# Sorted routed experts: splitting the weights on two engines and turning rows two units ahead

**Trace summary.** The page is one execution under the profiler, slowest core; times in us unless marked ns, Lnnn a source line. Parts: engine busy times, 40 slices in busy tenths (PEclk is TensorE's granted clock), DMA queues, the critical chain, the costliest instruction groups (busy, mean ns, idle before and its releaser), DMA issues. The chain is left out here.

```text
span 1523.8 us, 20591 instructions
## 1 busy us (share of the span) xinstructions
PE 1312.7 (86%) x6142; PEld 919.6 (60%) x6142; DVE 1134.9 (74%) x2447; ACT 1019.9 (67%) x2052; POOL 427.4 (28%) x423
## 2 busy tenths in 40 slices
PE   7825982889999999999999999999999998858981
PEld 5624772456666666665665666666666565646771
DVE  6914664778889789798798888978969877645663
ACT  4714761367787777867868778787786786555770
POOL 4641555530220212203203113022120300271553
PEclk8957997779999999999999999999999999789996
DMA  8535652110101101101011010110110101125543
GB/s 301 197 116 190 227 174 65 28 31 17 39 14 41 36 14 41 31 17 46 9 39 43 9 39 18 37 40 11 42 35 12 41 12 67 40 71 189 194 158 92
DMA packets 81518, 107.45 MB, mean 71 GB/s; under 512 B 24217, under 2 KB 65875, under 8 KB 73970
## 3 DMA queue, kind: packets, MB, share of 16 engines
q1 hardware_dynamic: 75520, 97.69, 21.8%
q0 software_dynamic: 5888, 8.46, 1.7%
HBM read 62.63 MB, written 27.74 MB: 59 GB/s over the span
## 5 line engine op out<-in xcount | busy, mean ns | idle before, releaser
L1181 DVE TENSOR_TENSOR w_hi<-hbuf,w_hi 128x512 fp32r<-128x512 f32 (+3 forms) x640 | 418.7, 655 | 99.1 <-ACT w_hi L825 57.2
L823 ACT ACTIVATE hbuf<-bank 128x512 f32<-128x512 f32 (+3 forms) x640 | 343.4, 537 | 209.9 <-PE bank L1483 100.0
L825 ACT ACTIVATE w_hi<-bank 128x512 fp32r<-128x512 f32 (+3 forms) x640 | 340.9, 533 | 0.0
L1118 DVE TENSOR_REDUCE max_part<-bank 128x1 f32<-128x512 f32 x384 | 260.9, 683 | 23.8 <-PE bank L1435 20.7
L644 POOL DMA_INDIRECT y_parts<-xn,row_u x120 | 117.1, 976 | 137.0 <-DVE xn L951 108.9
L1115 DVE CUSTOM_DVE_ANT_0 bank<-bank,mask_qk 128x128 f32<-128x128 f32 (+3 forms) x256 | 125.2, 492 | 32.6 <-PE bank L1435 32.1
L685 POOL TENSOR_TENSOR k_cross_B<-qk_stage,k_rows_B 64x512 fp32r<-64x512 f32 x32 | 42.1, 1316 | 376.8 <-ACT k_rows_B L774 376.7
L1505 PE MATMUL bank<-w_hi,w_lo 128*65 128x512 f32 (+1 forms) x320 | 127.5, 398 | 17.2 <-DVE w_hi L1181 16.1
L1435 PE MATMUL bank<-w_lo,w_hi 65*128 65x512 f32 (+2 forms) x320 | 139.3, 451 | 1.5 <-DVE max_part L1118 1.0
L1482 PE MATMUL bank<-w_hi,w_lo 67*128 67x512 f32 (+1 forms) x320 | 125.3, 392 | 10.2 <-ACT w_hi L825 6.4
L757 ACT ACTIVATE hbuf<-bank,bias_cols 128x512 f32<-128x512 f32 x120 | 84.1, 701 | 74.7 <-issue 66.0
(11 more groups left out here) (216 smaller groups left out, 2781.5 us busy)
## 6 DMA issues: line engine op xcount, KB each, us to landing
w_hi<-w_split SPq DMA_DIRECT2D x17, 1024.0 KB
w_lo<-w_split SPq DMA_DIRECT2D x15, 1024.0 KB, 4.8
xnT<-x_sorted SPq DMA_DIRECT2D x30, 258.0 KB, 5.1
w_split<-split SPq DMA_DIRECT2D x6, 1024.0 KB, 7.8
qk_stage<-in_L_ffn_W SPq DMA_DIRECT2D x16, 256.0 KB, 5.8
qk_stage<-y_parts SPq DMA_DIRECT2D x16, 256.0 KB, 4.8
xnT_lo<-w_lo SPq DMA_DIRECT2D x8, 512.0 KB, 4.9
xnT_hi<-w_hi SPq DMA_DIRECT2D x8, 512.0 KB, 6.5
```

Of the source, the lines that this page charges most:

```text
L823: act.activation(prob[:, n % 2, 0:width], bank[n % 2][:, 0:width], ACT.Exp, scale=SCALE)
L825: act.activation(prob_hi[:, n % 4, 0:width], bank[n % 2][:, 0:width], ACT.Exp, scale=SCALE)\
L1118: dve.reduce_max(max_part[:, i, part:part + 1], src, axis=AX.X).then_inc(mx_read, 1)
L1181: dve.tensor_tensor(prob_lo[:, n % 2, 0:width], prob[:, n % 2, 0:width], prob_hi[:, n % 4, 0:width].bitcast(F32), ALU.subtract).then_inc(p ...
```

**Old kernel.**

| what | before |
| --- | --- |
| time, median of 3 | 1525.85 us |
| profiled execution | 1525.76 us, span 1523.8 us |
| busy: TensorE, VectorE, ScalarE, GpSimd | 86%, 74%, 67%, 28% of the span |
| first stage: first turn of routed rows; unit 8's first layer | 103.61 us; 108.73 us |
| second stage: first turn of routed rows; unit 8's first layer | 1373.25 us; 1378.40 us |
| second stage: last second-layer matmul; GpSimd's last scatter instruction | starts at 1491.93 us; starts at 1505.35 us |

**Reference program.**

```python
xf = layernorm(x)
sh = gelu(einsum('td,sdh->sth', xf, sW1) + sb1); shared = (einsum('sth,shd->std', sh, sW2) + sb2).mean(0)   # 2 shared experts
vals, idx = top_k(xf @ rW + rb, 2); w = softmax(vals)                                                       # 8 routed, 2 chosen
y = einsum('eth,ehd->etd', gelu(einsum('td,edh->eth', xf, W1) + b1), W2) + b2                                # hidden width 512
x = x + 0.5 * (shared + sum over the two chosen experts of w * y)
```

**Change tried.**

- VectorE also makes the rest of the second-layer weights of all eight routed experts (`w2_lo`, 128x512), which GpSimd made before, partly between its scatters. The units after which weights are split move by one.
- The routing matmuls come one unit earlier, and the first row places are computed before the rests of unit 0's hidden values.
- SyncE loads the weights of the first two routed units ahead of its wait for the row scatter, then the rows of the first three; for later units it issues weights and then rows, as before. TensorE waits for a unit's weights itself.
- Rows are turned two units ahead in place of one, and a unit's result is turned back right after a later unit's first layer.
- VectorE copies results to a ring of four buffers in place of two, in the middle of its work on the hidden values.

```diff
-    SPLIT_AT = [0, 1, 2, 3, 5, 7, 8, 9]
-    LOW_AFTER = {6: S + 2, 10: S + 3, 18: S + 4, 28: S + 5}
+    Y_RING = 4
+    SPLIT_AT = [1, 2, 3, 4, 6, 7, 8, 9]
...
             def load_units(f):
                 sp.wait_ge(placed, 3 * f + 3)
-                sp.wait_ge(x_scattered, 16 * TOP * TILES * (f + 1))
                 if f == 0:
                     sp.wait_ge(b_saved, 16)
-                for i in range(ROUTED):
-                    load_unit(f, i)
-                    e = S + EARLY + i - 2
-                    if f == 0 and i >= 2 and e < ALL:
+                for i in range(2):
+                    load_weights(f, i)
+                if f == 0:
+                    for e in range(S + 4, S + 6):
                         save_split(e)
+                sp.wait_ge(x_scattered, 16 * TOP * TILES * (f + 1))
+                for i in range(XS):
+                    load_rows(f, i)
+                for i in range(2, ROUTED):
+                    load_weights(f, i)
+                    if i >= XS:
+                        load_rows(f, i)
+                    if f == 0 and 3 <= i < 5:
+                        save_split(S + 3 + i)
...
-                        if f == 0 and k * TILES + a + 1 in LOW_AFTER:
-                            lo_w2(LOW_AFTER[k * TILES + a + 1])
...
-            for e in range(S, S + 2):
-                lo_w2(e)
             scatter_x(0)
             second_choice(0)
-            for e in range(S + E - 2, ALL):
-                lo_w2(e)
...
                 dve.tensor_tensor(lo, w1_raw(e), hi.bitcast(F32), ALU.subtract).then_inc(w1_lo_routed, 1)
+                dve.wait_ge(w2_hi_routed, e - S + 1)
+                dve.tensor_tensor(w2_lo, w2_raw(e), w2_hi.bitcast(F32), ALU.subtract).then_inc(w2_lo_routed, 1)
...
-                for u in range(NU + 2):
-                    if u < NU:
-                        first_layer(u)
-                    if u == ROUTE_AT:
+                for u in range(SHARED):
+                    first_layer(u)
+                    if u == 0:
                         route()
-                    if SHARED <= u + 1 < NU:
-                        turn_rows(u + 1 - SHARED)
+                    else:
+                        second_layer(u - 1)
                     for g in RETURN_AT.get(u, []):
                         return_shared(g)
-                    if 1 <= u < NU + 1:
+                second_layer(SHARED - 1)
+                return_shared(GROUPS - 1)
+                turn_rows(0)
+                turn_rows(1)
+                for u in range(SHARED, NU):
+                    first_layer(u)
+                    if u - 2 >= SHARED:
+                        turn_output(u - 2 - SHARED)
+                    if u + 2 < NU:
+                        turn_rows(u + 2 - SHARED)
+                    if u > SHARED:
                         second_layer(u - 1)
-                    if SHARED <= u - 2 < NU:
-                        turn_output(u - 2 - SHARED)
+                turn_output(ROUTED - 2)
+                second_layer(NU - 1)
+                turn_output(ROUTED - 1)
```

More of the change, by code:

```diff
@@ L94, in macaron_kernel @@
     SLOTS = 4
-    ROUTE_AT = 1
     SHARE_AT = NU - 6
@@ L99, in macaron_kernel @@
     FILL = ROUTED * GQ * ROW // FILLS
-    RETURN_AT = {4: [0], 6: [1], 8: [2], 10: [3]}
+    RETURN_AT = {4: [0], 5: [1], 7: [2]}
+    Y_RING = 4
     EARLY = 4
-    SPLIT_AT = [0, 1, 2, 3, 5, 7, 8, 9]
-    LOW_AFTER = {6: S + 2, 10: S + 3, 18: S + 4, 28: S + 5}
+    SPLIT_AT = [1, 2, 3, 4, 6, 7, 8, 9]
     def slot_of(u):
@@ L263, in macaron_kernel @@
         xs = [xnT[:, i * GQ * ROW:(i + 1) * GQ * ROW].rearrange("p (a c) -> p a c", c=ROW) for i in range(XS)]
-        y_tok = [xn[:, i * GQ:(i + 1) * GQ, :] for i in range(2)]
+        y_tok = [xn[:, i * GQ:(i + 1) * GQ, :] for i in range(Y_RING)]
         y_back = w_all
@@ L293, in macaron_kernel @@
         w2_hi_ready, w2_lo_ready = sem("w2_hi_ready"), sem("w2_lo_ready")
-        w1_lo_routed, w2_hi_routed = sem("w1_lo_routed"), sem("w2_hi_routed")
+        w2_hi_routed, w1_lo_routed, w2_lo_routed = sem("w2_hi_routed"), sem("w1_lo_routed"), sem("w2_lo_routed")
         w_saved = [sem(f"w_saved_{e}") for e in range(ALL)]
@@ L302, in macaron_kernel @@
         y_tok_mm, y_tok_copied = sem("y_tok_mm"), sem("y_tok_copied")
-        y_scattered = [sem(f"y_scattered_{i}") for i in range(2)]
+        y_scattered = [sem(f"y_scattered_{i}") for i in range(Y_RING)]
         y_back_loaded = [sem(f"y_back_loaded_{g}") for g in range(GROUPS)]
@@ L333, in split_after, with wait_split @@
             return [S + e for e in range(E) if SPLIT_AT[e] == u]
-        def wait_w1_lo(engine, e):
+        def wait_split(engine, e):
             if e < S:
                 engine.wait_ge(w1_lo_ready, e + 1)
+                engine.wait_ge(w2_lo_ready, e + 1)
             else:
                 engine.wait_ge(w1_lo_routed, e - S + 1)
+                engine.wait_ge(w2_lo_routed, e - S + 1)
         def scatters_of(f, i):
-            return 16 * GQ * (f * sum(j % 2 == i % 2 for j in range(ROUTED)) + i // 2 + 1)
+            return 16 * GQ * (f * sum(j % Y_RING == i % Y_RING for j in range(ROUTED)) + i // Y_RING + 1)
         def loads_of(f, u):
@@ L373, in load_raw @@
                 if e >= RAW:
-                    wait_w1_lo(sp, e - RAW)
-                    sp.wait_ge(w2_lo_ready, e - RAW + 1)
+                    wait_split(sp, e - RAW)
                 sp.dma_start(w1_raw(e), sW1[e] if e < S else W1[e - S]).then_inc(w1_loaded[e], 16)
@@ L380, in save_split @@
             def save_split(e):
-                wait_w1_lo(sp, e)
-                sp.wait_ge(w2_lo_ready, e + 1)
+                wait_split(sp, e)
                 sp.dma_start(w_split[e], split_at(e).bitcast(F32)).then_inc(w_saved[e], 16)
@@ L387, in load_shared, with load_weights @@
                     sp.dma_start(slots[e].bitcast(F32), w_split[e]).then_inc(slot_loaded[e], 16)
-            def load_unit(f, i):
+            def load_weights(f, i):
                 u = SHARED + i
@@ L404, in load_unit, with load_rows @@
                   .then_inc(slot_loaded[slot], 16)
+            def load_rows(f, i):
                 if f * ROUTED + i >= XS:
@@ L413, in load_units @@
                 sp.wait_ge(placed, 3 * f + 3)
-                sp.wait_ge(x_scattered, 16 * TOP * TILES * (f + 1))
                 if f == 0:
                     sp.wait_ge(b_saved, 16)
-                for i in range(ROUTED):
-                    load_unit(f, i)
-                    e = S + EARLY + i - 2
-                    if f == 0 and i >= 2 and e < ALL:
+                for i in range(2):
+                    load_weights(f, i)
+                if f == 0:
+                    for e in range(S + 4, S + 6):
                         save_split(e)
+                sp.wait_ge(x_scattered, 16 * TOP * TILES * (f + 1))
[7 more added lines that the diff above has]
+                        save_split(S + 3 + i)
             def load_back(f):
-                for i in range(ROUTED - 2, ROUTED):
-                    sp.wait_ge(y_scattered[i % 2], scatters_of(f, i))
+                for i in range(ROUTED - Y_RING, ROUTED):
+                    sp.wait_ge(y_scattered[i % Y_RING], scatters_of(f, i))
                 for g in range(GROUPS):
@@ L619, in lo_w2 @@
             def lo_w2(e):
[L620 to L623, removed]
+                pool.wait_ge(w2_hi_ready, e + 1)
                 _, _, hi, lo = parts(split_at(e))
@@ L644, in scatter_y @@
                     pool.indirect_dma_start(y_parts, bass.IndirectOffsetOnAxis(row_u[:, i, a:a + 1], 0),
-                                            y_tok[i % 2][:, a, :], None, bounds_check=TOP * T - 1, oob_is_err=False)\
-                        .then_inc(y_scattered[i % 2], 16)
+                                            y_tok[i % Y_RING][:, a, :], None, bounds_check=TOP * T - 1, oob_is_err=False)\
+                        .then_inc(y_scattered[i % Y_RING], 16)
             rstd(0, 0)
@@ L749, in ffn @@
                 for u in range(NU):
-                    if u < NU:
[L751 to L762, removed]
-                    if SHARED <= u + 1 < NU:
-                        round_rows(u + 1 - SHARED)
+                    n = f * NU + u
+                    act.wait_ge(y_mm, n - 2 + 1 + CR_Y)
+                    for ht in range(HT):
+                        bias = b1T[:, u % S, ht:ht + 1] if u < SHARED else bias_cols[:, slot_of(u), ht:ht + 1]
+                        act.wait_ge(h_mm, n * HT + ht + 1)
+                        act.wait_ge(h_split, n * HT + ht - 2 * HT + 1 + CR_HS)
+                        act.activation(hbuf[:, u % 2 * HT + ht, :], bank[ht][:], ACT.Gelu, bias=bias)
+                        act.activation(h_hi[u % 2][:, ht, :], bank[ht][:], ACT.Gelu, bias=bias)\
+                           .then_inc(gelu_done, 1)
+                    if f == 0:
+                        for e in split_after(u):
+                            round_w1(e)
+                    if u == SHARED - 1:
```

(47 more changed lines are left out.)

**Estimate beforehand.** TensorE's waits for late-issued rows, and half-pace matmuls after them, were to bound the routed units. First stage +8, second +41: 1526 + 49 = 1575 us, shaded to 1572 us, range 1545 to 1592 us; slower 0.90.

**After the run.** The edit cost 3.9% of the run time.

The changed kernel takes 1584.99 us, the median of 4 runs (1582.38 to 1589.72), against 1525.57 us of the kernel before in the same runs: a ratio of 1.0393, with a 95% interval of 1.0367 to 1.0419. It is slower by some 59 us. The profiled execution has a span of 1580.6 us, 56.8 us more than before.

What follows compares the result with a forecast made beforehand.

Steps and rivals of the forecast that it cites:

- Loop: Routed units, both stages: TensorE waits about 4.5 us for rows in each of 11 units; 58 us more per stage.
- the other way: Whole kernel: transfers land early enough to keep the clock up, the loop costs 2 us a unit, 1515 us; faster 0.07.
- Clock: Turn and second layer after each wait: matmuls run at half pace, 0.63 us long, stretching both to about 5 us.
- The unit: Routed unit: 7.7 + 5 = 12.6 us, 5.3 us more than the 7.25 us before.
- The row the size was taken from: Profile row of the kernel before: matmuls 0.63 us long behind a 6.52 us wait, used for the 5 us term.
- Gains ahead of the loop: Before unit 8: first-stage scattering ends some 19 us sooner; unit 8 starts about 23 us sooner there, 6 in the second.
- The shorter tail: End of each stage: the larger ring shortens the tail by about 6 us.
- Sum: First stage 58 - 23 - 15 - 6, about 6 less on other gaps: +8; second 58 - 6 - 6, small gains: +41.
- the other gaps: First stage: about 6 us less on gaps other than those named, part of its +8.
- The step from 1575 to 1572 us: Whole kernel: the summed 1526 + 49 = 1575 us was shaded to a forecast of 1572 us.

**Why the prediction was right.**

The main cause of the slowdown is a closed loop: in each of 11 routed units of each stage TensorE waits about 4.3 us for rows that SyncE does not issue until the previous second layer's result has been taken out, because in SyncE's order they stand behind weights that wait for that take-out; and after each wait its matmuls run at a lower clock for a while. With only the order of issue changed, so that a unit's rows go out ahead of the previous unit's weights, the same kernel took 1438.06 us in place of 1584.99 us. The forecast was 1572 us, between 1545 and 1592 us; 1584.99 us was measured.

- **Loop.** The prediction said that turning rows two units ahead would put the turn between the first layer of unit u and the second layer of u-1, while the rows for it are issued only after u-2 is taken out: a wait of about 4.5 us in 11 units. Right: the trace has waits of 4.1 to 4.3 us in most of these units, after 2.5 us from take-out to issue (163.87 to 166.39) and 4.8 us from there to the turn (171.16). A line of the Trainium skill fits here (DMA: Bandwidth & Descriptors, "Rules for kernel authors"): issue the DMA early, compute, and wait late. The runs agree with the word early: with the rows' issue moved ahead of the wait their landing still took 5.0 us by the page of the profile, and TensorE showed no wait for them from 100 to 180 us.
- **What in the queue's order cost most.** With the rows left behind the same wait for the take-out, but issued before the unit's 1 MB of weights, the kernel took 1463.24 us. Issue came 1.7 us sooner in the unit read, the landing fell from 4.8 to 3.0 us, and the clock was 1.00 from 110 to 170 us. So of the 147 us between 1584.99 and 1438.06 us, 122 hang on the weights between wait and rows, and only 25 on the wait itself. The prediction named as the other way, for 1515 us, that transfers land early enough to keep the clock up; this kernel shows just that, and it is faster still.
- **Either half undone removes it.** With the rows turned one unit ahead again, and split ahead of the take-out as before, but everything else as changed, the kernel took 1465.12 us. That shows that the moved weight work, the larger ring and the new place of the copy are not the cause by themselves.
- **Clock.** The prediction said that after such a wait the matmuls would run at half pace, which the trace bears out: they last 0.63 us instead of 0.39 us and start 0.43 us apart instead of 0.23 us, and the granted clock of the routed stretch, 1.00 before, is 0.80. These are the 1.2 and 2.4 GHz levels in alternation. With dummy matmuls in the wait the time fell to 1555.2 us, some 30 us less. Estimated from the stretch between turn and take-out (5.66 and 5.47 us a unit in the two stages, 3.44 us with the rows issued ahead), the lower clock costs some 47 us and the waits themselves 94 us. The Trainium skill tells of the same pattern (TensorE: Matmul & The Clock Gate, "HAM oscillation"), of a loop in which each wait for a transfer sends the clock down again: "Every single K-tile." The trace agrees for all 22 units here: four to twelve of the twelve matmuls of the second layer behind the wait are slow, of 0.6 us and more.
- **The unit was sized a little short.** Predicted were 7.7 us from take-out to turn and 5 us for turn and second layer, put down as 12.6 us; its own rows give 2.5 + 5.1 = 7.6 us for the first. Measured were 13.0 us in the first stage and 12.85 us in the second. The mis-sized term is the second one, 5.66 and 5.47 us on average: in 17 of the 22 units seven to twelve of the 12 matmuls ran slow (all of them in the unit read, 6.25 us from turn to take-out), in the other five four or five. The row the size was taken from was a stall after which the clock came back within the layer. The landing was 0.3 us shorter than assumed.
- **Gains ahead of the loop.** Unit 8's first layer was predicted 23 and 6 us sooner in the two stages; it came 24.5 and 9.6 us sooner. In the first stage GpSimd's last scatter of rows starts at 73.73 us in place of 94.45 us, where 19 us sooner were predicted. In the second stage GpSimd had no weight work to lose; its first scatter starts 17.5 us after attention's last turn in place of 21.1 us, which fits the earlier routing. How much of the rest comes from weights loaded ahead, no run separates. The shorter tail was over-sized: 3.7 us per stage were gained, 6 us predicted; no run has the larger ring alone, so that it made this gain is not shown.
- **Sum.** The first stage with its tail cost 16.2 us (24.5 and 3.7 gained, 44.4 lost), where 8 were predicted; the second 41.6 us, where 41 were predicted. The difference of the first stage is the longer unit, a smaller gain on the other gaps and the smaller gain in the tail. That the second stage agrees to 1 us is partly luck: its units cost more than predicted and its tail gained less, and the earlier start of unit 8 and further small gains made up for both. The step from 1575 to 1572 us has no reason in the prediction; it forecast 46 us more than before, and 59 us were measured.

**What to carry to other kernels.**

Before work is moved earlier on one engine, follow its input back to its issue: if the issuing queue works in program order, a transfer is as late as the last wait ahead of it, even a wait that belongs to another transfer, and later still by whatever is issued between that wait and it. A lead of one unit more is worth something only when the load has that lead too. Here, against the kernel that turns rows one unit ahead and has all the rest of the change (1465.12 us), the same lead cost some 120 us with weights issued before rows (1584.99 us) and saved 27 us with rows ahead of weights (1438.06 us). In a trace such a loop is recognised by one wait that repeats in every unit with the same length, on a queue that moves less than before.

**What the runs showed of the hardware.**

- Reading a register from memory on SyncE (the expert's number) is a step of the queue that a timeline of busy time doesn't show: from the end of the take-out to the next issue pass 0.07 us without it (151.49 to 151.56, with rows issued first) and 0.81 us with it (164.62 to 165.43, in the changed kernel, where the issue also takes its address from the register).
- A 258 KB transfer of rows lands 4.8 us after its issue when 1 MB of weights was issued 0.96 us before it on the same queue, and 3.0 us when it goes first (medians of the page).
- A short wait does not settle the clock by its length alone: after a wait of 2.10 us in the kernel with dummy matmuls they soon ran at 0.63 us each, and after one of 2.34 us in the kernel with rows issued first the layer behind it ran at 0.39 to 0.40 us from its second matmul on (110.31 to 113.60). In the changed kernel itself the turn behind a wait of 4.15 us took 1.12 us (119.88), and the turn behind one of 4.12 us took 0.66 us (131.87), with the slow matmuls only after it.
